# Routing half of the tokens before the attention ends, and running their full expert tiles beside the tail

### What does this kernel compute?

```python
def attention(x, weight):                       # x: (4, 1024, 128), 16 heads of 8 columns
    y = x.reshape(b, t, nh, hs).transpose(0, 2, 1, 3)
    attn = softmax(einsum('bhtk,bhsk->bhts', y, y) / sqrt(hs))
    o = einsum('bhts,bsc->bhtc', attn, x).transpose(0, 2, 1, 3).reshape(b, t, nh * c)
    return o @ weight

def ffn(x):                                     # 8 experts, top 2, 512 inner columns
    h = x + einsum('bsh,oh->bso', layer_norm(x, ln1_g, ln1_b), attn_w)
    t = layer_norm(h, ln2_g, ln2_b).reshape(-1, 128)
    top_vals, top_idx = top_k(t @ gate_w.T, 2)
    comb = softmax(top_vals) scattered to (4096, 8)
    for e in range(8):
        out += comb[:, e:e + 1] * ((silu(t @ gate_proj[e].T) * (t @ up_proj[e].T)) @ down_proj[e].T)
    return h + out

x = x + layernorm(attention(layernorm(x), weight))
x = x + layernorm(ffn(layernorm(x), ...))
```

### What was edited?

The lists of the first two batches (16 of 32 row blocks) are made between the groups of the attention's iterations 14 and 15. Of those tokens only full tiles are formed, `NTA` = 25 of the 71. These 25 tiles run in a straight sequence of steps after the attention; each step of VectorE, TensorE and ScalarE holds the parts of one tile and one piece of the last batch's norms, mixing, gating or routing. The other `NTB` = 46 tiles run behind it, in the loop of before. The split of the gate and up weights moves into iterations 4 and 5, one expert at a time, all of it on VectorE. To make room for the weights, the rings of `e_hi` and `e_lo` go from four buffers to three, and the scores are issued two groups ahead. In the 25 tiles the gate and up products share three banks, and the down products have one. The iterations are all unrolled.

```diff
-RING = 4
-AHEAD = 3
+RING = 3
+AHEAD = 2
...
+NA = 2 * TB
+NTA = -(-(NA * P * TOPK - E * (P - 1)) // P)
+NTB = NTILE - NTA
+OUT = 16384.0
...
+SPLIT_ORDER = (6, 7, 0, 1, 2, 3, 4, 5)
+SPLIT_IT = IPB
+CHUNK_STEP = 17
...
+            def split_weights(k):
+
+                e = SPLIT_ORDER[k]
+                if k in (1, 2):
+                    sp.wait_ge(gu_lo_ready, k)
+                    sp.dma_start(low_dram[k - 1], gu_lo[:, E - 3, :].bitcast(F32)).then_inc(low_stored, 16)
+                if k in (1, E - 1):
+                    sp.wait_ge(low_stored, 16 * (1 if k == 1 else 2))
+                if k < E:
+                    sp.dma_start(gu_raw[:, min(e, E - 3), :], gu_w[:, e, :]).then_inc(raw_loaded[k], 16)
+
...
-            sp.wait_ge(head_added, 2 * NHEAD)
-            sp.dma_start(gu_raw[:], gu_w).then_inc(weights_loaded[0], 16)
+            sp.wait_ge(low_stored, 32)
+            sp.wait_ge(pv_done, GROUPS * (NHEAD - 1))
+            for i in range(2):
+                sp.dma_start(gu_lo[:, E - 2 + i, :].bitcast(F32), low_dram[i]).then_inc(weights_loaded[0], 16)
+            sp.wait_ge(pv_done, GROUPS * NHEAD - 2)
...
-                ring, val = i % RING, j % 2
+                ring, val = g % RING, j % 2
...
+            pe.wait_ge(mix_copied, NITEM - 1)
+            pe.wait_ge(gate_t_ready, ITERS - 6)
+            pe.wait_ge(head_added, 2 * NHEAD)
+            pe.wait_ge(slots_ready, 1)
+            pe.wait_ge(gu_lo_ready, E)
+            pe.wait_ge(weights_loaded[0], 32)
+            for j in range(-LOOK, NTA + 2):
+                if j == 1:
+                    pe.wait_ge(weights_loaded[1], 16)
+                step_a(j)
+                if j == 0:
+                    transpose_tail(0, 0)
+                if j == 1:
+                    multiply_tail(0, 0)
+                    transpose_tail(0, 1)
+                if j == 2:
+                    multiply_tail(0, 1)
+                    transpose_tail(0, 2)
+                if j == 3:
+                    multiply_tail(0, 2)
+                if j == 5:
+                    pe.wait_ge(mixed_added, TAIL_BANKS)
+                    for n in range(RB):
+                        tail_logit(TAIL_GATE - RB + n, gate_t[:, n * P:(n + 1) * P])
+                    transpose_tail(1, 0)
+                if j == 6:
+                    multiply_tail(1, 0)
+                    transpose_tail(1, 1)
+                if j == 7:
+                    multiply_tail(1, 1)
+                    transpose_tail(1, 2)
+                if j == 8:
+                    multiply_tail(1, 2)
+                if j == 10:
+                    ranks(2)
+                if CHUNK_STEP <= j < CHUNK_STEP + NCHUNK:
+                    ids_of_phase_b(j - CHUNK_STEP)
+            for c in range(NTA + 2 - CHUNK_STEP, NCHUNK):
+                ids_of_phase_b(c)
+
+            pe.wait_ge(slots_ready, 2)
+            each_tile_b(pe, step)
 
 
...
-                    if i == GROUPS - 1 and not (low == 0 and j == 0):
+                    if i == AHEAD and not (low == 0 and j == 0):
...
-                    act.activation(gu_hi[:], gu_raw[:], ACT.Copy).then_inc(gu_hi_ready, 1)
...
+            def split_weights(k, i):
+
+                e = SPLIT_ORDER[k]
+                if i == 1:
+                    dve.wait_ge(raw_loaded[k], 16)
+                    dve.tensor_copy(gu_hi[:, e, :], gu_raw[:, min(e, E - 3), :]).then_inc(gu_hi_ready, 1)
+                if i == 2:
+                    dve.wait_ge(gu_hi_ready, k + 1)
+                    dve.tensor_tensor(gu_lo[:, min(e, E - 3), :], gu_raw[:, min(e, E - 3), :], gu_hi[:, e, :],
+                                      ALU.subtract).then_inc(gu_lo_ready, 1)
...
+            def hots_a(c):
+
+                k, n = c * CHUNK // NA, slice(c * CHUNK % NA, c * CHUNK % NA + CHUNK)
+                need(dve, ids_a_psum, c // 2)
+                slot_one_hot(slot_hot_a[c % 2][:], slot_a, k, n)
+                done(tile_one_hot(tile_hot_a[:], slot_a, k, n, NTA))
+                ids = choice_ids[:, k * NT + n.start:k * NT + n.stop, :].unsqueeze(3).to_broadcast([P, CHUNK, 2, NTA])
+                dve.tensor_tensor(tile_ids_a[c % 2][:], tile_hot_a[:].unsqueeze(2).to_broadcast([P, CHUNK, 2, NTA]), ids,
+                                  ALU.mult).then_inc(hot_a_ready, 1)
...
+            def routing_a(it, slot):
+
+                n = slice(0, NA)
+                if it == ITERS - 2:
+                    if slot == 10:
+                        dve.wait_ge(logits_copied, NA // RB)
+                        best(0, n)
+                    if slot == 11:
+                        first_best(0, n)
+                    if slot == 12:
+                        take_out(n)
+                        best(1, n)
+                    if slot == 13:
+                        first_best(1, n)
+                        join_picks(n)
+                    return
+                if slot == 1:
+                    done(dve.tensor_tensor(rank_a[:], rank_a[:], scan_a[0][:], ALU.subtract))
...
+                if slot == 8:
+                    columns_of(slot_a, slot_ai)
+                if slot == 9:
+                    hots_a(0)
+                if slot == 11:
+                    hots_a(1)
+                if slot == 13:
+                    hots_a(2)
+                if slot == 14:
+                    hots_a(3)
...
+                if slot == 15:
+                    done(dve.tensor_scalar(done_e[:], start_a[:], -1.0, float(NTA), ALU.mult, ALU.add))
+                    done(dve.tensor_scalar(done_e[:], done_e[:], 0.0, None, ALU.max))
+                    done(dve.tensor_tensor(done_e[:], done_e[:], full_e[:], ALU.min))
+                    done(dve.tensor_scalar(done_e[:], done_e[:], float(P), None, ALU.mult))
+                    done(dve.tensor_tensor(past_a[:], tile_row[:, 0:NTA].unsqueeze(2).to_broadcast([P, NTA, E]), ends_a[1][:].unsqueeze(1).to_broadcast([P, NTA, E]), ALU.is_ge))
+                    done(dve.tensor_reduce(tile_ea_f[:], past_a[:], AXX, ALU.add))
...
+                    if low in (SPLIT_IT, SPLIT_IT + 1):
+                        split_weights(HPI * (low - SPLIT_IT) + j, i)
+                    if low >= ITERS - 2:
+                        routing_a(low, slot)
...
+            def tail(j):
+
+                if j == -4:
+                    res_normalise(1, halves_last[1])
+                if j == -3:
+                    res_again(0, halves_last[0], slice(TAIL_MIX, MID))
+                if j == -2:
+                    res_again(1, halves_last[1], slice(MID, NT))
+                if j == -1:
+                    normalise(in_zn, acc, slice(TAIL_MIX, MID), NB + 4).then_inc(norm_done, 1)
+                if j == 0:
+                    moments(acc, slice(TAIL_GATE, TAIL_MIX))
...
+                if j == 9:
+                    dve.wait_ge(tail_logits_psum, TAIL_BANKS)
+                    dve.wait_ge(logits_copied, NITEM - 3)
+                    done(dve.tensor_copy(logits[:, TAIL_GATE - RB:, :],
+                                         ps_tail_logits[:, 0:(NT - TAIL_GATE + RB) * E].rearrange("p (n e) -> p n e", e=E)))
+                    best(0, late)
+                    first_best(0, late)
+                if j == 10:
...
+                if CHUNK_STEP <= j < CHUNK_STEP + NCHUNK:
+                    chunk(j - CHUNK_STEP)
+
...
+            dve.wait_ge(ids_a_copied, 1)
+            dve.wait_ge(ids_a_psum, 2)
+            done(dve.tensor_tensor(ids_a[:].rearrange("p a j -> p (a j)"), ids_a[:].rearrange("p a j -> p (a j)"), ps_ids_a[1], ALU.add))
+            lists(ids_a[:, 0, :], ids_a[:, 1, :], slice(0, NTA), lists_a)
...
+            res_normalise(0, halves_last[0])
+
+            for j in range(-LOOK, NTA + 2):
+                tile_step(tile_a(j + 1), tile_a(j + LOOK), tile_a(j - 1), True)
+                tail(j)
+            for c in range(NTA + 2 - CHUNK_STEP, NCHUNK):
+                chunk(c)
...
```

More of the change, by code:

```diff
@@ L140, in build @@
         gate_wt_sb = sb("gate_wt_sb", [P, E])
+        w_head = [sb(f"w_head{i}", [P, C]) for i in range(2)]
+        z_sum = [sb(f"z_sum{i}", [P, TB]) for i in range(2)]
+        z_inv = [sb(f"z_inv{i}", [P, TB]) for i in range(2)]
+        ctx_t = sb("ctx_t", [P, 2, HALF])
+        pick = sb("pick", [P, TOPK, NT, E])
+        picked = sb("picked", [P, NT, E], BF16)
+        top = sb("top", [P, TOPK, NT])
+        token_of = sb("token_of", [P, NTILE], I32)
+        row_of = sb("row_of", [P, NTILE], I32)
@@ new lines, in build @@
+        work_a = sb("work_a", [P, TOPK, NA, E])
+        scan_a = [sb(f"scan_a{i}", [P, NA, E]) for i in range(2)]
+        rank_a = sb("rank_a", [P, NA, E])
+        full_e = sb("full_e", [P, E])
+        ends_a = [sb(f"ends_a{i}", [P, E]) for i in range(2)]
+        start_a = sb("start_a", [P, E])
+        done_e = sb("done_e", [P, E])
+        slot_a = [sb(f"slot_a{i}", [P, TOPK, NA]) for i in range(3)]
+        slot_ai = [sb(f"slot_ai{i}", [P, TOPK, NA], I32) for i in range(2)]
```

(144 more changed lines are left out.)

506 lines of the change are left out of this document (287 added, 219 removed).

### What does the profiler show before the change?

How to read it: one execution, slowest core, us unless ns; L and a number is a source line. 1 busy time by engine, 2 the same in 40 slices (tenths; PEclk the granted TensorE clock), 3 DMA queues, 4 the chain that set the end, 5 groups by cost and what they waited for, 6 DMA issues and landing times.

```text
span 1376.2 us, 24407 instructions
## 1 busy us (share of the span) xinstructions
PE 1242.3 (90%) x6759; PEld 962.1 (70%) x6760; DVE 1091.4 (79%) x2273; ACT 1150.2 (84%) x2029; POOL 291.1 (21%) x298
## 2 busy tenths in 40 slices
PE   2899999999999999999999999999994249999970
PEld 2677777777777777777777777777774238888860
DVE  6788888889988898988889888989887974443338
ACT  5999999999999999999999999999990236666645
POOL 6000000001111111211112111112112026666645
PEclk9999999999999999999999999999997559999995
DMA  4751111131111113211111221111104001111125
GB/s 125 240 167 35 35 36 47 37 96 36 48 39 35 39 36 95 56 38 34 38 40 48 68 67 38 34 46 42 40 23 184 23 14 41 46 47 46 46 63 154
DMA packets 61730, 83.41 MB, mean 61 GB/s; under 512 B 9360, under 2 KB 38160, under 8 KB 61424
## 3 DMA queue, kind: packets, MB, share of 16 engines
q1 hardware_dynamic: 57136, 73.50, 18.6%
q0 software_dynamic: 4544, 9.32, 2.4%
HBM read 61.35 MB, written 20.38 MB: 59 GB/s over the span
## 4 chain that ended last, share of the span: by engine, by line
PE 88%; DVE 7%; ACT 2%; issue 1%; DMA 1%; POOL 1%; SPq 0%; DVEq 0%; ACTq 0%
PE ps_acc L648 55%; PE ps_acc L660 8%; PE ps_s L616 8%; PE ps_s L815 7%; PE ps_acc L803 4%; PE ps_acc L796 2%; DVE stats L1005 1%; DVE acc L1015 1%; DVE z_t L1279 1%; PE ps_acc L823 1%; PE ps_acc L689 1%; DMA gu_raw<-back_dram 1%; ACT gu_hi L939 1%; PE ps_acc L666 0%; ACT e_full L907 0%
## 5 line engine op out<-in xcount | busy, mean ns | idle before, releaser
L907 ACT ACTIVATE e_full<-ps_s 128x1024 f32<-128x1024 f32 x512 | 523.6, 1043 | 35.2 <-PE ps_s L616 35.2
L648 PE MATMUL ps_acc<-e_hi,val_hi 128*128 128x512 f32 x1024 | 430.7, 421 | 0.0
L917 ACT ACTIVATE e_hi<-e_full 128x1024 fp32r<-128x1024 f32 (+1 forms) x512 | 410.3, 870 | 0.0
L648 PE MATMUL ps_acc<-e_lo,val_hi 128*128 128x512 f32 x1024 | 403.9, 394 | 0.0
L648 PE MATMUL ps_acc<-e_hi,val_lo 128*128 128x512 f32 x1024 | 400.9, 391 | 0.0
L1153 DVE TENSOR_TENSOR e_lo<-e_full,e_hi 128x1024 fp32r<-128x1024 f32 x256 | 312.8, 1222 | 62.9 <-ACT e_hi L917 61.0
L1156 DVE TENSOR_TENSOR e_lo<-e_full,e_hi 128x1024 fp32r<-128x1024 f32 x256 | 311.7, 1217 | 0.0
L648 PEld LDWEIGHTS ps_acc<-e_hi,val_hi 128*128 128x128 f32 x1024 | 192.2, 188 | 92.0 <-issue 57.0
L648 PEld LDWEIGHTS ps_acc<-e_hi,val_lo 128*128 128x128 f32 x1024 | 192.7, 188 | 45.3
L648 PEld LDWEIGHTS ps_acc<-e_lo,val_hi 128*128 128x128 f32 x1024 | 192.9, 188 | 31.9
L1151 DVE CAST e_hi<-e_full 128x512 fp32r<-128x512 f32 x256 | 107.2, 419 | 60.9 <-ACT e_full L907 41.9
(11 more groups left out here) (180 smaller groups left out, 1294.9 us busy)
## 6 DMA issues: line engine op xcount, KB each, us to landing
stack_l<-xt_dram SPq DMA_DIRECT2D x128, 128.0 KB
stack_r<-xt_dram SPq DMA_DIRECT2D x256, 64.0 KB
xt_dram<-staged SPq DMA_DIRECT2D x12, 512.0 KB, 6.0
w_head<-w_attn SPq DMA_DIRECT2D x64, 64.0 KB, 1.8
gu_raw<-gu_w SPq DMA_DIRECT2D x1, 4096.0 KB, 12.3
val_hi<-xn_dram SPq DMA_DIRECT2D x6, 512.0 KB, 3.6
val_lo<-xn_dram SPq DMA_DIRECT2D x6, 512.0 KB, 4.6
x_sb<-x SPq DMA_DIRECT2D x4, 512.0 KB, 5.9
```

Source lines behind the costliest of these rows:

```text
L648: last = pe.matmul(ps_acc[j % 2][:, half, :], v[val][:, s, :], e[ring][:, 2 * side + half, :], start=(i == 0 and side == 0 and n == 0), st ...
L907: act.activation(e_full[:, slot % 2, 2 * side:2 * side + 2, :], ps_s[:, 2 * side:2 * side + 2, :], ACT.Exp, scale=SCALE, accum_out=z_sum[j ...
L917: act.activation(e_hi[i % RING][:, units, :], e_full[:, slot % 2, units, :], ACT.Copy).then_inc(hi_act, 1)
```

### How fast was the old version?

| | |
|---|---|
| median of three runs | 1379.28 us (1379.12 to 1379.37) |
| the profiled execution's own time | 1378.83 us |
| its span in the profile | 1376.2 us |
| mean granted TensorE clock | 0.955 |
| TensorE busy | 1242.3 us (90%) |
| ScalarE busy | 1150.2 us (84%) |
| VectorE busy | 1091.4 us (79%) |
| GpSimd busy | 291.1 us (21%) |

### What was predicted before the run?

Each stage behind the attention was taken as bound by one engine, VectorE and then TensorE at 2.83 us a tile. 1379.3 - 39 gained behind the attention + 16 paid back inside it gave about 1357 us, range 1337 to 1382.

### Did it help?

New time over old: 1.0288, so slower.

| | before | after |
|---|---|---|
| median | 1379.20 us | 1418.16 us (1417.63 to 1422.90) |
| ratio, 95% interval | | 1.0288 (1.0276 to 1.0301) |
| span of the profiled execution | 1376.2 us | 1416.1 us |
| last weighted product of the attention starts | 1040.6 us | 1054.6 us |
| projection behind it starts | 1041.8 us | 1055.8 us |

The account below looks back on a forecast made before the run.

Parts of the forecast that it names:

- 25 tiles leave the loop, 71 us.: Tile loop behind the attention: 25 tiles fewer at TensorE's pitch of 2.83 us each, 71 us saved.
- The attention pays back some 16 us: Inside the attention: added routing, weight split and shorter ring were to cost 16 us of the 39 gained behind it.
- 12 for the routing: Attention iteration 15: of an estimated 20 us of routing on VectorE, 11 to 13 us were to show.
- 4 for the weight split and the shorter ring: Inside the attention: the moved weight split and the shorter ring might cost another 4 us.
- The stretch between the attention and the loop grows from 87 to 119 us: Up to the first product of the remaining tiles: 87 - 10 + 28 + 3 - 4 + 15, 32 us longer.
- 9 us less for the weight split: Stretch behind the attention: the weight split, 8.8 us on VectorE, leaves, besides about 1 us of waiting.
- 28 more for the tiles: Stretch behind the attention: VectorE's work for 25 tiles at 1.14 us each adds 28 us.
- 3 more: Stretch behind the attention: making the first lists was estimated to add 3 us.
- 4 less: Stretch behind the attention: narrower one-hot tables were estimated to give 4 us back.
- some 15 us for steps: Stretch behind the attention: VectorE tail pieces and TensorE tiles waiting for one another, fewer product banks and cold start, 15 us.
- A cold start: Stretch behind the attention: included in the some 15 us for waiting steps, with no size of its own.
- The strongest way to a slower time: Attention, two groups ahead: TensorE held 0.7 us a head, 64 times, 45 us, giving 1402; slower overall had chance 0.14.

### Why was the prediction wrong, and where it was right?

The main cause: the 25 tiles that were to run beside the last batch ran in lockstep with it. Their 24 intervals from one down product to the next took 149.0 us, where the tile loop needs 67.9, above all because in the written order each step on one engine waited for something that another put out late in the same step. With the same work in another order (the copy of the down product ahead of the rows' low part on VectorE, the chunks' parts one and two steps later on ScalarE and TensorE) the kernel took 1378.6 us in place of 1418.2, level with before. So the order alone was worth the 39 us that the change had lost. It is not the whole way to the 1357 us that were forecast: 22 us were still missing then (the prediction's own terms add up to 1356).

- **25 tiles leave the loop, 71 us.** Right: from the loop's first gate product to the end it was 71.4 us less.
- **The attention pays back some 16 us** (12 for the routing, 4 for the weight split and the shorter ring). Near in sum, though the parts were not: it ended 14.0 us later, and all of that was lost in the last iteration, where the first lists are made. At 976 us, ahead of it, both kernels had started 2868 of the attention's 3072 products of exponentials and values. So the weight split, the shorter ring and the unrolling came to nothing together, and no run separates them. In the undisturbed part there were 1583 matmuls in 300 us against 1577.
- **The stretch between the attention and the loop grows from 87 to 119 us.** This step failed; it took 184.8 us. The work was counted well, though VectorE did not quite work alone there: from 1043.0 to 1120.0 us it was busy for 70.8 of 77.0 us and TensorE for 23.8. VectorE was busy for 76.1 us of this stretch before, to which the prediction's terms for its work (9 us less for the weight split, 28 more for the tiles, 3 more, 4 less) give 94; it was busy for 92.7. The term that was mis-sized was "some 15 us for steps in which a piece of the tail on VectorE and a tile on TensorE wait for one another, the products' fewer banks and a cold start included", an estimate that no row stood behind. With the other terms as forecast, 104 us, it was 81 us. With the two edits of order the stretch was 142.6 us and the term 39; with the third edit below, 137.3 and 33. What the edits showed of it:
  - The down products share one bank, and VectorE's copy out of it stood behind an instruction that waits for ScalarE and for TensorE's last transpose. A plain step took 4.27 us, 1.44 over the loop's pitch. Moving the copy forward alone took 9.9 us off the kernel, and three steps then had the loop's 2.83 us, though the down products still had one bank and the gate and up products three. A second bank for these products was not tried. The Trainium skill, page "PSUM — Partial Sum Buffer", section "PSUM bank collisions raise a hardware error", says that two engines must not use one bank in the same partitions at once, even at different addresses. By that rule a second place in the same bank would not have freed the product. No run here shows that; the trace shows only a product that starts about a quarter of a microsecond after the copy has left the bank.
  - VectorE's, ScalarE's and TensorE's parts of a chunk stood in the same step. TensorE waited 3.73 us for each of the first four and 0.2 to 2.7 for the last four, and eight intervals took 58.2 us. Setting the parts one and two steps apart alone made them 28.3 and took 27.4 us off.
  - On GpSimd two square roots stood ahead of gathers; behind them, with the other two edits in place, the kernel was 6.5 us faster, at 1372.1 us.
- **A cold start.** TensorE's clock was granted at 0.54 in the first tiles and 0.72 in the chunks. Six gate and up products, 1.39 us at full clock, took 2.92 us at the start of the loop, in the kernel before as well. The Trainium skill, page "TensorE: Matmul & The Clock Gate", Part 1, has two rates, full and half, set by how busy the array has been. The trace agrees: gate and up products started 0.43 us apart at the start of the 25 tiles, where TensorE had been busy for only 3.2 of the 12.7 us before, and 0.23 apart from 1083.3 us on. But the clock was little of a cause of its own: with matmuls put in the gaps it rose to 0.90 and 0.94, and the median fell by 3.9 us of the 39; with the parts of the chunks set apart and no such matmuls it was 1.00 over the chunks.
- **The strongest way to a slower time** was to be the shorter distance of the scores, 45 us inside the attention. It was to cost 0.7 us a head, a figure that no row gave. The kernel did end slower, by 39 us, but not in that way: the undisturbed attention lost nothing. A step pitch of the 25 tiles, read from the order of the waits, was the rival to price.

What stays open: with all three edits the stretch is still 137.3 us (1056.0 to 1193.3), 18 more than forecast, and the kernel gains 0.5% only. VectorE is busy for 91.8 of these us, and for 93% of the time in the eight intervals with chunks; how the rest splits between VectorE's work and the waits of the first steps was not tried, nor was it tried what in the last iteration costs the attention its 14.0 us.

### What carries over to other kernels?

When two stages are woven into one sequence of steps, the sum of each engine's work is only a lower bound. Write down for each wait in which step, and at which place in it, the other engine puts out what is waited for; a cycle that passes once through three engines in a step can set the pitch of the step. Put a consumer one or two steps behind its producer, put instructions that free a shared bank ahead of those that wait for other engines, and keep short dependent work out of the queue ahead of gathers. If TensorE's clock is low, look for the waits first.

### What did the runs show of the hardware?

- Ten unread matmuls of 128 x 512 in each gap held the granted clock at 0.94 in place of 0.72; the eight steps took 54.0 us in place of 58.2. With the waits taken out by the order of the steps they took 28.3, at a clock of 1.00.
- A use of the exponential between SiLUs costs ScalarE two table loads of 1.28 us each. They stand in the step of the picks, where the interval is 8.0 us in the kernel after and 7.3 with all three edits. The SiLU behind the second load starts as soon as the load has ended:

```profile
1141.24 1.28 ACT L1125 ACT_TABLE_LOAD   x1
1144.09 0.23 ACT L1125 ACTIVATE comb<-tmp 128x32 f32<-128x32 f32 x1 [1.56 <-DVE tmp L1589]
1144.34 1.28 ACT L1102 ACT_TABLE_LOAD   x1
1145.63 0.60 ACT L1102 ACTIVATE silu_g<-ps_s 128x512 f32<-128x512 f32 x1
```
